# A four-layer spectral mixing kernel: channels written out, the second product in two parts, and a forward transform of sums and differences

## The chip, the cores and the metric

One core of a Trainium2 chip runs the whole program. The metric is the device time in microseconds, the median of the runs of one kernel. The kernel runs in fp32 throughout.

## The reference

The input x has the shape (B, N, C, S) = (8, 8, 11, 384): batch, node, channel, signal. Four layers of the same form follow each other, each with its own complex mask of 384 x 384 for every node j and channel c. Cut to what matters, a layer is:

```
g    = groupnorm(x)                        # 32 groups of 12 along S, over nodes, channels
sig  = fft(g, axis=-1)
mask = softmax(|km|, axis=-2) * exp(1j * angle(km))
prod = sig[:, :, None] * conj(sig)[:, None]
corr = mean(irfft(prod[..., :half], n=S))
sm   = einsum('bics,jcst->bijct', sig, mask)   # first product
tm   = einsum('bjct,jcst->bjcs', sig, mask)    # second product
entangled = cos(pol) * irfft(sig * sm) + sin(pol) * irfft(sig * tm)
mix  = exp(-0.5 * ((corr - mean) / std) ** 2)
x    = x + sum_j(mix * entangled + (1 - mix) * g) / N
```

The softmax runs over the rows of a mask, so each of the 352 masks (8 nodes, 11 channels, 4 layers) has to be turned, normalised and turned back before it is used.

## The kernel before

The program is one block per engine, with semaphores set and awaited by hand; the order on every engine is the order in which its block is written. Work is cut into tiles, one per mask: tile t = ((layer * 11 + channel) * 8 + j). SyncE loads a mask of 1152 KB (`raw`, eight buffers). A tile then passes through the engines over several steps: ScalarE squares it (`take_squares`, L418), GpSimd adds real and imaginary squares (`sum_squares`, L513), TensorE turns the sum into `QT` (`transpose_squares`, helper line L641), ScalarE takes the inverse magnitude by a logarithm and an exponential (`inverse_magnitude`, L425 and L427), VectorE makes magnitudes and their maximum (`magnitudes`, L908 and L911), ScalarE the exponentials (`exponentials`, L433), GpSimd the weights `wT` (`weights`, L519 and L521). TensorE turns weights and mask into the PSUM tiles `WR` and `IS`, and VectorE makes the natural mask `En` (`mask_natural`, L920 and L921) and the transposed one `Et` (L925 and L930). From `En` TensorE makes the first product (`products_sm`, L681), which VectorE multiplies by the other signal `zspread` (`products`, L951) and GpSimd sums over j (L535). From `Et` and the scaled signal `szT` TensorE makes the second product (`products_tm`, L703): after every four tiles, in steps 2 and 6 of a channel, 96 instructions in one go. Each of four tiles fills 16 of a group of 32 PSUM rows.

Every engine has a function `step(base, j, ...)`, and step j of a channel (layers, channels and steps count from 0) works on tile j for the products and on tiles j+1 to j+6 for what comes ahead of them. So the engines are chained: `magnitudes` on VectorE stands ahead of `mask_natural`, that ahead of `copy_z` in odd steps, and so on.

The signal for `products` takes a way through DRAM: GpSimd scales it (`scaled_signal`, L528), TensorE turns two nodes of it at a time (`turn_z`, after the first product of the odd steps, L641), VectorE copies them out of PSUM (`copy_z`, L937 and L938), SyncE writes them to `z_rows` and reads them back spread over the partitions (`spread_z`, L362 and L367). SyncE's one queue holds the mask loads too; each waits until its buffer's old `Et` is made.

A channel is finished in the next one: in step 1 TensorE's `finish_smears` (L778 and L783), VectorE's `finish_smears` (L964 and L970) and GpSimd's `finish_sum` (L540, `Yt`); in step 2 `finish_y` on TensorE (L792, the inverse transform) and `finish_x` on VectorE (L981 to L983). Statistics of the new x follow in steps 3, 4 and 6.

Channels go in pairs, rows 0 to 63 of the partitions for the even, 64 to 127 for the odd one, and both signals of a pair are transformed at once during the odd channel before them: GpSimd normalises (`normalise`, L566 and L568, step 1), TensorE turns (`fetch_x`, step 3) and multiplies by the transform's table (`fetch_sig`, L768, 24 instructions in step 4 and 12 in step 5), ScalarE copies the result to `sig_even` and `signext` (L466 and L467). The signal lies folded in memory: the second half of the samples runs backwards.

In a layer the head comes first (means, variances, mixing factors, the first pair's transform), then a hardware loop of five pairs of channels, then the last channel written out. The loop's body holds two channels, so a layer jumps back four times. To make all passes alike, the first channel of a layer finishes an empty one: x has an unused row ahead for that.

Of the kernel before, what the change touches and what calls it, by code (L numbers as in the profile page):

```python
# [30 lines left out]
LAYERS = 4  # L31
# [20 lines left out]
ADDS = N - 1  # L52
TINY = 1e-17
# [20 lines left out]
def constants():  # L74
# [23 lines left out]
    dft = np.stack([np.cos(ang), -np.sin(ang)], 1)[folded(s)].reshape(SCH, P, 2, S).transpose(1, 0, 2, 3)  # L98
# [10 lines left out]
def smear_layers(nc, x, masks, pols, means, stds, const_d, dft_d, idft_d, out):  # L109
    ctx = ExitStack()  # L110
    with ctx:
# [19 lines left out]
        Et = sb("Et", P, 4, 2, SCH, HALF)  # L131
# [13 lines left out]
        xall = sb("xall", P, PAIRS + 1, S)  # L145
        scr = sb("scr", P, PIECE, S)
        xn = scr[:, 1, :]
        gmean = sb("gmean", P, G)
        gsum = sb("gsum", P, PAIRS + 1, G)
        gtmp = scr[:, 0, 0:PAIRS * G].rearrange("p (c g) -> p c g", g=G)  # L150
        gtot = sb("gtot", P, G)
        m2 = sb("m2", P, PAIRS + 1, G)
# [13 lines left out]
        dft = sb("dft", P, SCH, 2, S)  # L166
# [88 lines left out]
        centred = sem("centred")  # L255
        gmean_ready = sem("gmean_ready")
# [20 lines left out]
        class Tally:  # L277

            def __init__(self, before, per_pair, after):
                self.before, self.per_pair, self.after, self.n, self.base = before, per_pair, after, 0, 0

            def layer(self, l):
                self.start = self.n
                self.base = self.first = l * (self.before + C // 2 * self.per_pair + self.after) + self.start
                self.n = 0

            def pair(self, pair):
                assert self.n == self.before, (self.n, self.before)  # L290
                self.base, self.n = self.first + self.before + pair * self.per_pair, 0

            def pairs_done(self):
                assert self.n == self.per_pair, (self.n, self.per_pair)
                self.base, self.n = self.first + self.before + C // 2 * self.per_pair, 0

            def end(self):
                assert self.n == self.after, (self.n, self.after)
# [5 lines left out]


# [12 lines left out]
        def prologue(step):  # L318

            for g in range(-AHEAD, 0):  # L320
                step(0, g)

# [10 lines left out]
        def _(eng):  # L333
# [12 lines left out]
            for h, rows in enumerate(HALVES):  # L346
                eng.dma_start(xall[rows, 1:1 + PAIRS - h, :],
                              x.rearrange("b i c s -> (b i) c s")[:, h::2, :]).then_inc(consts_loaded, 16)
            for j in range(1, 4):
                load(0, 0, j)  # L350
            eng.dma_start(dft[:, :, :, :].rearrange("p a b s -> p (a b s)"), dft_d).then_inc(tables_loaded, 16)
# [25 lines left out]
            for l in range(LAYERS):  # L377
                if l > 0:
                    refill(l, 0, l * C)
                spread_z(l * C, 0)  # L380
                with eng.Fori(0, C // 2) as pair:
                    it = l * C + pair * 2
                    refill(l, pair * 2 + 1, it + 1)
                    spread_z(it + 1, 0)
                    refill(l, pair * 2 + 2, it + 2)
                    spread_z(it + 2, 0)
# [6 lines left out]
            eng.wait_ge(x_final, past((C + 1) * LAYERS))  # L393
            for h, rows in enumerate(HALVES):
                eng.dma_start(out.rearrange("b i c s -> (b i) c s")[:, h::2, :],
                              xall[rows, 1:1 + PAIRS - h, :]).then_inc(stored, 16)
# [8 lines left out]
        def _(eng):  # L405
# [30 lines left out]
            def step(base, j, fetch=None, f=None, odd_copies=None):  # L436
# [3 lines left out]
                if j in (4, 5) and fetch is not None:  # L440
                    fetch_sig(fetch, f, j - 4, 0)
                if j == 4 and odd_copies is not None:
                    eng.wait_ge(Yt_ready, past(f + 1))
# [14 lines left out]
            def fetch_sig(fetch, f, part, at):  # L458

                eng.wait_ge(sig_psum, past(2 * fetch + part + 1))  # L460
                if part == 0:
                    eng.wait_ge(Yt_ready, past(f + 1))
# [11 lines left out]
            with eng.Fori(0, LAYERS) as l:  # L474
# [16 lines left out]
                fetch_sig(l * FETCHES, l * (C + 1) - 1, 0, 0)  # L491
                fetch_sig(l * FETCHES, l * (C + 1) - 1, 1, 512)

                def channel(c, fetch, odd_copies):
                    it = l * C + c
                    for j in range(N):
                        step(it * N, j, fetch, it + l, odd_copies)

                with eng.Fori(0, C // 2) as pair:
                    channel(pair * 2, None, l * FETCHES + pair + 1)  # L500
                    channel(pair * 2 + 1, l * FETCHES + pair + 1, None)
                channel(C - 1, None, None)
# [3 lines left out]
        def _(eng):  # L506
# [30 lines left out]
            def finish_sum(f):  # L537

                eng.wait_ge(u_ready, f + 1)
                eng.tensor_tensor(Yt[:, :, :], Yt[:, :, :], tail[:, :, 1, :], ALU.add).then_inc(Yt_ready, 1)  # L540

            def mix_rows(c, l, f):

                eng.wait_ge(mix_ready, l + 1)
                eng.wait_ge(t1_psum, past(f + 1))
# [9 lines left out]
            def normalise(f, pair, l, before):  # L555
# [5 lines left out]
                v = by_group(xn)  # L561

                def spread(a):
                    return a.unsqueeze(2).to_broadcast([P, G, GE])

                eng.tensor_tensor(v, by_group(xall[:, pair + 1, :]), spread(mean[:, :]), ALU.subtract).then_inc(centred, 1)  # L566
                eng.wait_ge(centred, before + 1)
                eng.tensor_tensor(v, v, spread(rstd[:, :]), ALU.mult).then_inc(xn_ready, 1)  # L568

            def deviations(row, it):  # L570

                eng.wait_ge(gmean_ready, it + 1)
                v = by_group(scr[:, 0, :])
                eng.tensor_tensor(v, by_group(xall[:, row, :]), gmean[:, :].unsqueeze(2).to_broadcast([P, G, GE]),
                                  ALU.subtract).then_inc(dev_made, 1)
                eng.wait_ge(dev_made, it + 1)
                eng.tensor_tensor(v, v, v, ALU.mult).then_inc(dev_ready, 1)

            def step(base, j, it=None, f=None, par=None, next_signal=None, row=None, fetches=None, next_pair=None, l=None, before=None):
# [606 lines left out]
```

## Time and profile before

| | |
|---|---|
| median of 3 runs | 2720.8 us (2717.53 to 2725.47) |
| the profiled execution | 2733.77 us, span 2732.0 us |
| mean granted TensorE clock | 0.963 |
| busy: TensorE | 2392.8 us, 88% |
| busy: ScalarE | 2291.7 us, 84% |
| busy: VectorE | 2146.7 us, 79% |
| busy: GpSimd | 2142.4 us, 78% |
| TensorE's weight loads | 2269.6 us, 83% |
| moved by DMA | 536.11 MB, 196 GB/s |

The span runs from the first to the last instruction; the execution's own time has a little around it. A busy share is a mean over the span. PE is TensorE, PEld its weight loads, DVE is VectorE, ACT ScalarE, POOL GpSimd, SP SyncE. A matmul in fp32 is shown as two instructions. Rows of stretches give the stretch and its length in us, then the busy us (and instructions) of PE, PEld, DVE, ACT and POOL, the granted clock, the DMA share and GB/s. "[2.30 <-DMA zspread<-z_rows]" behind a row says that the engine stood idle for 2.30 us ahead of it, until that transfer; "issue" means that the profile shows nothing that it waited for.

### The profile page before, as it was taken

To read this page: it belongs to the slowest core of one execution; us is meant where nothing else is said; L and a number is where in the kernel's file an instruction comes from. 1 tells how busy PE (TensorE), PEld (TensorE's weight loads), DVE (VectorE), ACT (ScalarE), POOL (GpSimd) and SP (SyncE) were. 2 spreads that over 40 slices of the span, in tenths; PEclk is the share of its full clock that TensorE was granted. 3 is DMA by queue.
4 is the path that set the end of the run, shared out by engine and by line. 5 is a ranking of instruction groups with operands and counts; after the bars stand their busy time and mean duration, and the time that the engine had idled before them with its cause. 6 is when DMAs were issued, how large, how long until landed. Compare 5 with 4: busy or idle time off the path is not lost. (4 is left out here: it accounts for less than half of the span.)

```text
span 2732.0 us, 74284 instructions
## 1 busy us (share of the span) xinstructions
PE 2392.8 (88%) x24740; PEld 2269.6 (83%) x24740; DVE 2146.7 (79%) x5629; ACT 2291.7 (84%) x3468; POOL 2142.4 (78%) x1951
## 2 busy tenths in 40 slices
PE   3899899999699989999869898898986988999897
PEld 3888888888688888888868888888886888888897
DVE  5778787788687878878868887787876877878786
ACT  4889898898588888889949888898985988988897
POOL 2779788788487888888848887787884877878886
PEclk8999999999899999999989999999998999999999
DMA  5666666666366666666636666666663666666664
GB/s 185 199 197 217 191 213 209 201 213 202 120 210 189 216 199 204 210 197 213 204 116 210 198 213 199 197 218 196 209 202 121 210 197 204 209 198 214 190 210 149
DMA packets 291946, 536.11 MB, mean 196 GB/s; under 512 B 17128, under 2 KB 153704, under 8 KB 291432
## 3 DMA queue, kind: packets, MB, share of 16 engines
q1 hardware_dynamic: 291560, 531.00, 62.8%
q8 instruction: 238, 3.90, 0.6%
q14 instruction: 148, 1.21, 0.1%
HBM read 495.07 MB, written 35.86 MB: 194 GB/s over the span
## 5 line engine op out<-in xcount | busy, mean ns | idle before, releaser
L513 POOL TENSOR_TENSOR qsum<-squares 128x1152 f32<-128x1152 f32 x357 | 752.2, 2107 | 101.4 <-ACT squares L418 100.5
L418 ACT ACTIVATE squares<-raw 128x2304 f32<-128x2304 f32 x358 | 756.0, 2112 | 2.4 <-POOL qsum L513 2.4
L433 ACT ACTIVATE expT<-expT,negk 128x384 f32<-128x384 f32 x1065 | 644.2, 608 | 103.7 <-DVE negk L911 100.8
L519 POOL TENSOR_TENSOR wT<-wT,expT 128x768 f32<-128x768 f32 x355 | 649.7, 1830 | 78.1 <-ACT expT L433 76.6
L908 DVE CUSTOM_DVE_ANT_0 expT<-QT,wT 128x384 f32<-128x384 f32 x1065 | 533.1, 550 | 92.7 <-ACT wT L427 79.1
L425 ACT ACTIVATE wT<-QT,tiny 128x1152 f32<-128x1152 f32 x356 | 432.8, 1216 | 175.0 <-PE QT L641 173.1
L681 PE MATMUL IS<-En,sig_even 128*128 128x193 f32 x2304 | 460.2, 353 | 119.6 <-DVE prod L951 57.9
L681 PEld LDWEIGHTS IS<-En,sig_even 128*128 128x128 f32 x2304 | 404.3, 203 | 146.7 <-issue 146.7
L641 PE MATMUL QT<-cst,qsum 128*128 128x128 f32 x3204 | 423.3, 279 | 22.1 <-DVE kmax L908 11.9
L427 ACT ACTIVATE wT<-wT 128x1152 f32<-128x1152 f32 x356 | 414.8, 1165 | 11.3
L641 PEld LDWEIGHTS QT<-cst,qsum 128*128 128x128 f32 x3204 | 373.0, 145 | 31.7 <-issue 23.4
L930 DVE TENSOR_TENSOR Et<-IS,wT 128x579 f32<-128x579 f32 x353 | 267.6, 758 | 145.6 <-PE IS L641 141.4
L681 PE MATMUL IS<-En,sig_odd 128*128 128x193 f32 x1920 | 347.6, 330 | 10.2 <-DVE prod L951 9.2
L641 PE MATMUL IS<-cst,raw 128*128 128x128 f32 x2118 | 303.2, 279 | 38.8 <-DVE zrow L938 37.8
L681 PEld LDWEIGHTS IS<-En,sig_odd 128*128 128x128 f32 x1920 | 309.4, 189 | 23.9 <-issue 23.8
L641 PEld LDWEIGHTS IS<-cst,raw 128*128 128x128 f32 x2118 | 283.0, 212 | 54.4 <-DVE zrow L938 52.9
L641 PE MATMUL WR<-cst,raw 128*128 128x128 f32 x2124 | 311.7, 283 | 0.0
L535 POOL TENSOR_TENSOR acc<-acc,prod 128x386 f32<-128x386 f32 x308 | 291.8, 948 | 14.8 <-DVE prod L951 13.8
L641 PE MATMUL WR<-cst,wT 128*128 128x128 f32 x2124 | 247.2, 252 | 42.2 <-DVE Et L925 40.2
L641 PEld LDWEIGHTS WR<-cst,raw 128*128 128x128 f32 x2124 | 282.4, 213 | 0.0
L920 DVE SCALAR_TENSOR_TENSOR En<-raw,WR 128x579 f32<-128x579 f32 x353 | 267.6, 758 | 2.4
L921 DVE TENSOR_TENSOR En<-raw,WR 128x579 f32<-128x579 f32 x353 | 265.0, 751 | 0.0
(142 smaller groups left out, 3166.1 us busy)
## 6 DMA issues: line engine op xcount, KB each, us to landing
raw<-L_knowledge_mask SPq DMA_DIRECT2D x358, 1152.0 KB, 7.4
zspread<-z_rows SPq DMA_DIRECT2D x352, 193.0 KB, 3.4
z_rows<-zrow SPq DMA_DIRECT2D x352, 96.5 KB, 3.1
dft<-dft_table SPq DMA_DIRECT2D x1, 1152.0 KB, 16.4
xall<-x SPq DMA_DIRECT2D x1, 576.0 KB
out<-xall SPq DMA_DIRECT2D x1, 576.0 KB, 4.9
cst<-consts_table SPq DMA_DIRECT2D x1, 516.0 KB
xall<-x SPq DMA_DIRECT2D x1, 480.0 KB
```

Source lines behind the costliest of these rows:

```text
L418: eng.activation(squares[:, :, :], raw[:, j % RAW, :, :], ACT.Square).then_inc(squares_ready, 1)
L425: eng.activation(w, QT[:, :, 0:S], ACT.Ln, bias=tiny2[:, 0:1]).then_inc(ln_done, 1)
L427: eng.activation(w, w, ACT.Exp, scale=-0.5).then_inc(rinv_ready, 1)
L433: e = eng.activation(a, a, ACT.Exp, bias=negk[:, j % 4, k:k + 1], accum_out=zsum[:, j % 4, k:k + 1])
L513: eng.tensor_tensor(qsum[:, j % 2, :, :], v[:, :, :, 0], v[:, :, :, 1], ALU.add).then_inc(qsum_ready, 1)
L519: eng.tensor_tensor(w[:, 0:2, :], w[:, 0:2, :], e[:, 0:2, :], ALU.mult)
L535: eng.tensor_tensor(a, a, prod[:, :, :], ALU.add).then_inc(acc_done, 1)
L641: return eng.transpose(out, in_, cst[0:k, 0:k])
L681: last = eng.matmul(SM, sigs[par][:, m, (1 - ri) * BI:(3 - ri) * BI], En[:, j % 2, ri, m, :], start=(m == 0 and ri == 0), stop=(m == SCH - ...
L908: eng.tensor_tensor_reduce(expT[:, j % 2, k, :], QT[:, k, 0:S], wT[:, j % 4, k, :], 1.0, 0.0, ALU.mult, ALU.max, kmax[:, j % 4, k:k + 1]). ...
L920: eng.scalar_tensor_tensor(En[:, j % 2, 0, :, :], v[:, :, 0:HALF, 0], TINY, WN, ALU.add, ALU.mult)
L930: eng.tensor_tensor(Et[:, j % 4, 1, :, :], IM, w, ALU.mult).then_inc(Et_ready, 1)
```

## The change

Three things are changed.

1. The loop over pairs goes: all eleven channels of a layer stand one after the other in the program; the loop over the four layers stays. Channel numbers are constants, and what belongs to "the channel before" is left out in the first channel of a layer, with x's unused row.
2. The second product of four tiles is made in two parts of 48 instructions: the first 97 columns in the step in which all 96 stood, the other 96 columns at the end of the step after it. `Et` gets a fifth slot for that, and the copies of `tm` move from steps 3 and 7 to step 4 and to step 0 of the next channel. `mask_natural` waits for a piece of the product in four steps rather than two.
3. The forward transform of a real signal is made from sums and differences of its two halves: cosines need only the 193 sums, sines the 191 differences. `normalise` gets two more operations, and TensorE multiplies with two blocks of 128 rows for each part in place of three: 24 instructions for 36. The table has four rows of 384 instead of six.

```diff
+ETSLOT = (0, 1, 2, 3, 4, 1, 2, 3)
...
-    dft = np.stack([np.cos(ang), -np.sin(ang)], 1)[folded(s)].reshape(SCH, P, 2, S).transpose(1, 0, 2, 3)
+    dft = np.zeros((P, 4, S))
+    dft[:, 0] = np.cos(ang)[:P]
+    dft[:REST, 1] = np.cos(ang)[P:HALF]
+    dft[REST:, 2] = -np.sin(ang)[1:S // 2 - P]
+    dft[:, 3] = -np.sin(ang)[S // 2 - P:S // 2]
...
-        Et = sb("Et", P, 4, 2, SCH, HALF)
+        Et = sb("Et", P, TMJ + 1, 2, SCH, HALF)
...
+        fore, back = scr[:, 1, 0:HALF], scr[:, 1, HALF:2 * HALF]
+        xn = bass.AP(fore.tensor, fore.offset, [fore.ap[0], (HALF + 1, 2), (1, S // 2)])
+        xf = sb("xf", P, S)
...
 # SyncE
-                spread_z(l * C, 0)
-                with eng.Fori(0, C // 2) as pair:
-                    it = l * C + pair * 2
-                    refill(l, pair * 2 + 1, it + 1)
-                    spread_z(it + 1, 0)
-                    refill(l, pair * 2 + 2, it + 2)
-                    spread_z(it + 2, 0)
+                for c in range(C):
+                    spread_z(l * C + c, 0)
+                    if c < C - 1:
+                        refill(l, c + 1, l * C + c + 1)
...
 # GpSimd, normalise
-                eng.tensor_tensor(v, v, spread(rstd[:, :]), ALU.mult).then_inc(xn_ready, 1)
+                eng.tensor_tensor(xn_groups, xn_groups, by_half(rstd), ALU.mult).then_inc(xn_made, 1)
+                eng.wait_ge(xn_made, before + 1)
+                eng.tensor_tensor(xf[:, 0:HALF], fore, back, ALU.add)
+                eng.tensor_tensor(xf[:, HALF:S], fore[:, 1:S // 2], back[:, 1:S // 2], ALU.subtract).then_inc(xn_ready, 1)
...
 # TensorE
+            def products_tm_piece(j, piece, n):
+                at = TM0 + piece * WIDE
+                for k in range(SCH):
+                    for ri in range(2):
+                        for g in range(TMJ):
+                            jg = j - TMJ + 1 + g
+                            a = (1 - ri) * B
+                            last = eng.matmul(WR[g * TMCOLS:g * TMCOLS + 2 * B, at:at + n], szT[:, k, jg, a:a + 2 * B],
+                                              Et[:, ETSLOT[jg], ri, k, piece * TMP:piece * TMP + n],
+                                              start=(k == 0 and ri == 0), stop=(k == SCH - 1 and ri == 1))
                 return last
...
-                    if it is not None and (j + 1) % TMJ == TMJ - 1:
-                        products_tm(t + 1, j + 1, it * TMH + (j + 1) // TMJ).then_inc(tm_psum, 1)
+                    if it is not None and j % TMJ == TMJ - 2:
+                        products_tm(t + 1, j + 1, it * TMH + j // TMJ).then_inc(tm_psum, 1)
+                    if it is not None and j % TMJ == TMJ - 1:
+                        products_tm_piece(j, 1, HALF - TMP).then_inc(tm_psum, 1)
...
-                if j == 1:
-                    finish_smears(it, 1 - par)
-                if j == 2:
-                    finish_y(f, 1 - par)
+                if j == 1 and c > 0:
+                    finish_smears(it, 1 - c % 2)
+                if j == 2 and c > 0:
+                    finish_y(it, 1 - c % 2)
...
-                        for k in range(SCH):
-                            last = eng.matmul(IS[:, a:a + P], dft[:, k, ri, m * P:(m + 1) * P],
-                                              xT[:, k, :], start=(k == 0), stop=(k == SCH - 1))
+                        for k in range(2):
+                            last = eng.matmul(IS[:, a:a + P], dft[:, 2 * ri + k, m * P:(m + 1) * P],
+                                              xT[:, ri + k, :], start=(k == 0), stop=(k == 1))
...
-                with eng.Fori(0, C // 2) as pair:
-                    even_signal(l * FETCHES + pair + 1)
-                    channel(pair * 2, 0, None)
-                    odd_signal(l * (C // 2) + pair + 1)
-                    channel(pair * 2 + 1, 1, l * FETCHES + pair + 1)
-                even_signal(l * FETCHES + FETCHES)
-                channel(C - 1, 0, None, True)
+                for c in range(C):
                     it = l * C + c
...
                     for j in range(N):
-                        step(it * N, j, it, it + l, par, fetch, last)
+                        step(it * N, j, it, c, l * FETCHES + c // 2 + 1 if c % 2 == 1 else None, c == C - 1)
...
 # VectorE, step
-                    mask_natural(t + 1, j + 1, 0 if it is None else it * TMH + (j + 1) // TMJ)
+                    mask_natural(t + 1, j + 1, 0 if it is None else it * 2 * TMH + {0: 0, 3: 1, 4: 2, 7: 3}.get(j, 0))
                 if it is not None:
-                    if j % TMJ == TMJ - 1:
-                        copy_tm(j // TMJ, it, f)
+                    if j == 0 and c > 0:
+                        copy_tm(1, it - 1)
+                    if j == TMJ:
+                        copy_tm(0, it)
```

## Rows read from the trace of the kernel before

**Rows 1.** Busy time by engine in stretches of layer 1: ten channels, odd, jumped-to, plain.
```profile
794.60:1373.80 579.20, 527.01 (x5556) 502.26 (x5555) 468.70 (x1224) 510.54 (x770) 481.93 (x439) 0.98 0.67 206
1144.30:1201.20 56.90, 53.49 (x577) 51.32 (x576) 47.48 (x123) 51.75 (x82) 48.65 (x46) 1.00 0.68 209
1201.20:1260.50 59.30, 52.64 (x538) 49.79 (x537) 46.40 (x122) 50.46 (x74) 47.53 (x44) 0.94 0.65 201
1317.50:1373.80 56.30, 49.73 (x537) 47.08 (x536) 45.93 (x121) 49.89 (x73) 47.03 (x42) 1.00 0.67 211
```

**Rows 2.** Waits of the whole span: us in total, times, longest us.
```profile
DVE prod L951 <- DMA zspread<-z_rows: 71.9, 82, 2.4
...
PE IS L681 <- issue: 49.6, 16, 3.3
...
DVE acc L951 <- DMA zspread<-z_rows: 43.5, 28, 3.2
```

**Rows 3.** Timeline of VectorE in the plain channel: start us, us, instruction, idle before.
```profile
1316.22 0.21 DVE L938 COPY zrow<-WR 48x65 f32<-48x65 f32 x1
...
1326.18 0.62 DVE L951 SCALAR_TENSOR_TENSOR acc<-IS,mixcol,zspread 128x386 f32<-128x386 f32 x1 [2.30 <-DMA zspread<-z_rows]
...
1345.38 0.21 DVE L938 COPY zrow<-WR 48x65 f32<-48x65 f32 x1
...
1355.67 0.62 DVE L951 SCALAR_TENSOR_TENSOR prod<-IS,mixcol,zspread 128x386 f32<-128x386 f32 x1 [2.28 <-DMA zspread<-z_rows]
...
1359.44 0.21 DVE L938 COPY zrow<-WR 48x65 f32<-48x65 f32 x1
...
1367.92 0.62 DVE L951 SCALAR_TENSOR_TENSOR prod<-IS,mixcol,zspread 128x386 f32<-128x386 f32 x1 [0.33 <-DMA zspread<-z_rows]
```

**Rows 4.** Timeline of VectorE in steps 1 and 2 of layer 2's first channel.
```profile
1418.07 0.69 DVE L964 TENSOR_TENSOR shared<-sig_odd,IS 128x512 f32<-128x512 f32 x1
...
1419.28 0.75 DVE L920 SCALAR_TENSOR_TENSOR En<-raw,WR 128x579 f32<-128x579 f32 x1
...
1424.86 0.16 DVE L911 TENSOR_REDUCE negk<-kmax 128x3 f32<-128x3 f32 x1
...
1427.68 0.79 DVE L920 SCALAR_TENSOR_TENSOR En<-raw,WR 128x579 f32<-128x579 f32 x1
```

**Rows 5.** Timeline of the head of layer 2: a row of 192 elements, the transform.
```profile
1394.10 0.36 DVE L1087 TENSOR_TENSOR scr<-scr,rstd 128x192 f32<-128x192 f32 x1
...
1398.68 6.06 PE L768 MATMUL IS<-shared,dft 128*128 128x128 f32 x36 [0.82 <-DVE xj L1107]
```

**Rows 6.** Timelines: the second product and step 3 (plain channel), step 7 (odd channel).
```profile
1340.40 2.19 PE L703 MATMUL WR<-Et,szT 128*16 128x97 f32 x96
...
1344.10 0.35 DVE L956 COPY tmall<-WR 128x194 f32<-128x194 f32 x1
...
1345.17 0.28 DVE L937 COPY zrow<-IS 48x128 f32<-48x128 f32 x1 [0.72 <-PE WR L641]
...
1199.78 0.28 DVE L937 COPY zrow<-IS 48x128 f32<-48x128 f32 x1 [0.41 <-PE WR L641]
```

**Rows 7.** Timeline of TensorE in step 4 of the odd channel.
```profile
1174.53 2.94 PE L768 MATMUL IS<-shared,dft 128*128 128x128 f32 x24 [0.81 <-DVE Et L930]
```

**Rows 8.** Groups by line, whole span: count, busy us, mean ns, idle before.
```profile
L521 POOL TENSOR_TENSOR wT<-wT,expT 128x193 f32<-128x193 f32 x355 | 212.4, 598 | 0.0
```

**Rows 9.** Timelines of GpSimd and TensorE in steps 1 to 3 of the odd channel.
```profile
1155.68 0.73 POOL L540 TENSOR_TENSOR Yt<-Yt,shared 128x256 f32<-128x256 f32 x1 [2.71 <-DVE Yt L970]
...
1168.75 0.35 POOL L528 TENSOR_TENSOR szT<-sig_odd,zinv 128x72 f32<-128x72 f32 x1
...
1170.48 0.27 PE L641 MATMUL IS<-cst,szT 128*48 128x128 f32 x1
```

**Rows 10.** Timeline of VectorE around the first trip of layer 2.
```profile
1406.95 0.21 DVE L938 COPY zrow<-WR 48x65 f32<-48x65 f32 x1
...
1415.68 0.62 DVE L951 SCALAR_TENSOR_TENSOR acc<-IS,mixcol,zspread 128x386 f32<-128x386 f32 x1 [3.21 <-DMA zspread<-z_rows]
```

## What was predicted

> **What bounds the kernel now.** I first cut the span where `mask_transposed_im` starts on a channel's first mask and compared channels of one layer [rows 1]. In the ten channels behind a layer's first, TensorE is busy 91% of the time, ScalarE 88%, the others 81 to 83%: time is lost between engines, not on one. A channel that follows a jump back of the pair loop takes 59.3 us at a mean clock of 0.94, an odd one 56.9 and the plain even one behind the loop 56.3 us, both at 1.00. Jumped-to and plain channel do nearly the same work.
>
> Then I read who waits. At 16 places, which are the jumps back (4 in each of 4 layers), TensorE waits about 3.1 us for nothing that the profile shows, and VectorE waits 71.9 + 43.5 = 115.4 us in all for `zspread`, the scaled signal on its way through DRAM [rows 2].
>
> Third I followed that way through the plain channel: from the end of `copy_z` (its second copy starts at the time shown and takes 0.21 us) to the product that needs it. Three of the four trips are 1316.43 to 1326.18, 1345.59 to 1355.67 and 1359.65 to 1367.92 us: 9.75, 10.08 and 8.27, mean 9.37, each with VectorE waiting at its end [rows 3]. Four of them fill 37.5 of the channel's 56.3 us; the other 18.8 lie between a product and the next copy. So copy z, to DRAM and back, multiply, copy the next is the loop that closes last in a plain channel. ScalarE is the next floor: 510.5 us busy in ten channels [rows 1], 51.1 each.
>
> **The change, part by part.** The sum is made against the profiled execution (2733.8 us, of which 1.8 lie outside its span of 2732.0). The median of the three runs is 2720.8, 0.5% lower, so gains are taken off the median times 0.995. Less than 0.3% (8 us) cannot be told from no change.
>
> *Written-out channels.* The 16 jumps go; the 3 of the layer loop stay. One is worth 59.3 - 56.3 = 3.0 us. That this is no more than the wait, though the clock is low behind it, I read so: a late start gives the z trip time. 16 x 3.0 = 48 us. Bounds: 2 each if the plain channel's lacking work (one copy on ScalarE, one turn of z) explains the rest (32), 3.1 each if just the wait counts (50).
>
> *No empty finish in a layer's first channel.* Until now steps 1 and 2 of channel 0 finish a channel that isn't there. On VectorE `finish_smears` stands ahead of `mask_natural` from 1418.07 to 1419.28, and `finish_x`, with its wait for `finish_y` on TensorE, from 1425.02 (the end of `negk`) to 1427.68 [rows 4]. Behind `mask_natural` are `copy_z` and the products that TensorE waits for. That is 1.2 + 2.7 = 3.9 us a layer; I take 3.5, since the z trip will then wait a little. 14 us; bounds 6 (half, less a trip's wait) and 16. The statistics and deviations that go too lie in later steps, behind z's waits, and count as nothing.
>
> *The folded transform in the head.* 36 matmul instructions take 6.06 us; 24 take 4.04, and the first two thirds come 1.35 us earlier. Against it VectorE makes two more sums ahead of them, 0.36 us each by a row of 192 elements [rows 5]. 0.6 us remain on the first part, up to 1.3 on the second; 0.8 x 4 = 3 us, bounds 0 and 5. The table is a third smaller; its load lies beside the start-up and counts as nothing.
>
> *The second product in halves, even channels.* 96 small matmuls hold TensorE 2.1 us at the end of steps 2 and 6 [rows 6]; now steps 2, 3, 6, 7 end with 1.05 us each. Steps 3 and 7 so begin 1.05 us earlier on TensorE, and the copy of `tm` (0.35 us) no longer stands ahead of `copy_z`. In step 3 VectorE waits 0.72 us there for the turned z, in step 7 of the channel shown 0.41 [rows 6]. So `copy_z` comes 0.35 + 0.72, at most 1.05, and 0.35 + 0.41 = 0.76 us earlier: 1.8 us of the 18.8 go. The copies of `tm` and the later halves move to steps 4 and 0, into the waits for z (2.28 and 2.30 us, [rows 3]); without that cover a copy costs 0.35 us on VectorE and a half 1.05 us on TensorE, each twice a channel. The later half has no wait of its own, and the fifth `Et` slot keeps what it still reads. The least is nothing, if a trip just waits longer; I take 1.1, nearer to the rows. 24 x 1.1 = 26 us (0 to 43).
>
> *Transform and halves in odd channels.* The first 24 matmul instructions of `fetch_sig` take 2.94 us behind a wait of 0.81 us for `Et` [rows 7]. A third goes, 0.98 us, and half as much in step 5; but the moved half of 1.05 us now stands in that wait. The price is on GpSimd: two more sums of 193 and 191 elements, 0.60 us each by a row of 193 [rows 8], in step 1 behind `weights`. GpSimd runs almost unbroken from 1155.68, where VectorE's `Yt` frees it, to the scaled signal at 1168.75 to 1169.10, which TensorE turns at 1170.48 [rows 9]. The slack is 1.4 us; TensorE comes 1.05 earlier and GpSimd 1.2 later, so the turn will wait 0.9 us for GpSimd and step 3 gains nothing in odd channels. Queued behind the two sums are `mix_rows`, the scaled signal, the sum over j and the squares; only the scaled signal is short of slack. Left are 0.8 us in step 4, 0.4 in step 5 and 0.76 in step 7: 1.9. The least is a loss of 0.4, if only GpSimd's lateness shows. I take 1.3, nearer to the rows: 20 x 1.3 = 26 us (-8 to 38).
>
> *Sum.* 48 + 14 + 3 + 26 + 26 = 117, on the median 116: **2604 us**. All low ends give 30 off (2691), all high ends 152 (2569).
>
> *The trip itself* keeps its two transfers and its queue. In the head, where little else moves, it takes from 1407.16 to 1415.68, 8.5 us [rows 10], against 9.4 in a channel that moves 211 GB/s [rows 1]. On a line through these, 4% more bytes per us lengthen a trip by 0.04 us, or 6 us in 176 trips. The Trainium skill, page "DMA: Bandwidth & Descriptors", section "Latency and other measured facts", has the HBM access latency grow from 0.2 us on average to 2 us at high load. It speaks against this change, and the trace agrees in direction; by it the sum would be 2610, by the shown lengths alone 2604.
>
> **The rivals.**
> - *The trip takes the halves back.* If each product still waits for z until the same moment, channels run at 56.3 and 56.9 us and 48 + 14 + 3 = 65 remain: **2656 us**. For it: the plain channel's products wait for z. Against it: `copy_z` waits for TensorE too, so the trip's start can move.
> - *The trip at its shortest.* At 8.27 us each a channel would be 4 x 8.27 + 17.0 = 50.1, under ScalarE's 51.1; ten channels then give 511 for 579.2, and 272 + 17 come off: **2433 us** at the end of this road. For it: the 10.08 may be a chance meeting with mask loads. Against it: mask loads go out in pairs right behind each z load, on the same queue.
> - *Slower: the trip grows*, as its transfers meet mask loads that are issued closer together. The channels of today average 57.9 us; with 17.0 us of other work, and 17 us gained in head and first channel, the balance is at (57.9 + 0.4 - 17.0) / 4 = 10.3 us a trip. At 10.6 us it is 0.3 x 4 x 40 = 48 us more: **2769 us**. For it: one of three trips stands at 10.08. Against it: the two others.
> - *The jumps' cost comes back*, if straight code also waits for instructions: 117 - 48 = 69, **2652 us**. Against it: the plain channel is straight code behind the loop and runs at 56.3.
>
> **How the numbers follow.** The forecast, with its own range of 2570 to 2635: 0.60. The halves taken back or the jumps' cost returning, around 2654: 0.24. The trip near its shortest, under 2555: 0.09. No change: 0.03. Slower: 0.04. Leaving out the last two, most of the shortest trip and some of the second case, the range is **2555 to 2662**. Faster 0.93, same 0.03, slower 0.04.
>
> **What would show it.** No 3 us wait of TensorE between channels and a full clock through all of them; even channels at 55.2 and odd ones at 55.6 us; 24 matmul instructions a fetch, in about 2.0 and 1.0 us; `copy_z` of step 3 without its wait for TensorE in even channels; the turn of z waiting for GpSimd in step 3 of odd ones. The prediction is wrong if trips average under 8.5 or over 10 us, or if ScalarE's waits for `QT` end so that it runs through.

## The result, and the profile after

| | before | after |
|---|---|---|
| median | 2721.8 us (4 runs, 2717.5 to 2725.5) | 2611.1 us (4 runs, 2607.2 to 2612.6) |
| ratio | | 0.9592, 95% interval 0.9574 to 0.9610 |
| profiled span, granted clock | 2732.0 us, 0.963 | 2610.8 us, 0.978 |

The change saves 110.6 us; forecast were 116 (2604 us). The executions of one kernel lie 5 to 8 us apart here and up to 27 us in the experiments (2602.4 to 2628.9), and a profile shows a single one. So in what follows the size of a part comes from medians, and a profile says where it lies.

The stretches of layer 1 again, between starts of `mask_transposed_im`: us, busy us (instructions) of PE, PEld, DVE, ACT and POOL, clock, DMA share, GB/s. Ten channels, an even one, two odd ones.

```profile
761.96:1317.80 555.84, 518.28 (x5494) 487.11 (x5493) 475.87 (x1224) 509.56 (x770) 485.96 (x449) 0.99 0.69 214
1039.02:1092.64 53.62, 50.18 (x539) 47.09 (x538) 47.00 (x122) 50.48 (x74) 47.99 (x44) 1.00 0.71 222
1092.64:1149.54 56.90, 52.96 (x566) 49.83 (x565) 49.22 (x123) 51.55 (x82) 49.39 (x48) 1.00 0.67 210
1206.16:1261.89 55.73, 52.80 (x566) 49.81 (x565) 46.79 (x123) 51.64 (x82) 49.36 (x48) 1.00 0.69 212
```

Against [rows 1]: ten channels take 555.8 us for 579.2, at full clock. An even channel takes 53.6 for 59.3 where it was jumped to. The odd ones are of two kinds: one of 55.7, as forecast (55.6), and one of 56.9, no shorter than before. The long one has 2.4 us more of VectorE's busy time for the same 123 instructions.

The waits of the whole span: us in total, times, longest us.

```profile
ACT wT L425 <- PE QT L644: 77.1, 117, 1.6
...
DVE prod L946 <- DMA zspread<-z_rows: 68.1, 71, 2.9
...
DVE acc L946 <- DMA zspread<-z_rows: 35.5, 38, 2.6
...
ACT squares L418 <- POOL qsum L509: 23.8, 21, 2.4
```

TensorE's 16 waits of 3.1 us at the jumps [rows 2] are gone. VectorE still waits 68.1 + 35.5 = 103.6 us for z, for 115.4 before. Over all trips at whose end VectorE stands idle for over 0.05 us, whatever the profile names as the cause, the mean from the end of `copy_z` to the product is 8.81 us (134 of them) after and 8.79 (132) before, worked out from the starts and ends of L932 and L946, and of L938 and L951. Over those alone that the rows above put down to the transfer it is 8.93 (109) and 8.85 (110). The trip did not change.

VectorE in step 3 of a long and of a short odd channel:

```profile
1431.73 0.28 DVE L931 COPY zrow<-IS 48x128 f32<-48x128 f32 x1 [0.96 <-PE WR L644]
...
1432.74 0.53 DVE L992 TENSOR_REDUCE gsum<-xall 64x32 f32<-64x384 f32 x1
1433.31 2.98 DVE L1002 TENSOR_SCALAR gmean<-gsum 128x32 f32<-128x32 f32 x1
1436.21 0.75 DVE L924 TENSOR_TENSOR Et<-IS,wT 128x579 f32<-128x579 f32 x1
...
2073.43 0.64 DVE L1002 TENSOR_SCALAR gmean<-gsum 128x32 f32<-128x32 f32 x1
2073.99 0.75 DVE L924 TENSOR_TENSOR Et<-IS,wT 128x579 f32<-128x579 f32 x1
```

GpSimd in the first of these channels, then (last two rows) in the second:

```profile
1431.80 2.10 POOL L509 TENSOR_TENSOR qsum<-squares 128x1152 f32<-128x1152 f32 x1
1433.87 1.83 POOL L515 TENSOR_TENSOR wT<-wT,expT 128x768 f32<-128x768 f32 x1
1435.65 0.60 POOL L517 TENSOR_TENSOR wT<-wT,expT 128x193 f32<-128x193 f32 x1
1437.64 0.35 POOL L524 TENSOR_TENSOR szT<-sig_odd,zinv 128x72 f32<-128x72 f32 x1 [1.39 <-DVE zinv L894]
...
2071.93 2.10 POOL L509 TENSOR_TENSOR qsum<-squares 128x1152 f32<-128x1152 f32 x1
...
2074.00 1.84 POOL L515 TENSOR_TENSOR wT<-wT,expT 128x768 f32<-128x768 f32 x1
```

TensorE in the first channel:

```profile
1431.16 0.27 PE L644 MATMUL IS<-cst,szT 128*48 128x128 f32 x1 [0.76 <-POOL szT L524]
...
1437.01 2.05 PE L775 MATMUL IS<-shared,dft 128*128 128x128 f32 x16 [1.40 <-DVE Et L924]
```

The group mean, 32 elements, is busy for 2.98 us in the one channel and 0.64 in the other. It ends at 1436.29, when GpSimd's row of operations without a gap ends (1436.25). `mask_transposed_im` stands behind it, and TensorE's transform waits 1.40 us for that. In the second channel the group mean ends at 2074.07, behind the first GpSimd operation that it met (2074.03). This is so throughout: in this kernel, in the one before and in the five experiments that leave the group mean on VectorE, all 284 of them end 0.03 to 0.06 us behind the end of a GpSimd operation. In 11 of the 20 odd channels the group mean takes 2.8 to 3.0 us, and these channels take 56.88 to 58.93 us, 57.51 in the mean; the nine others take 55.45 to 56.40, mean 55.83. Before the change nearly all odd ones took 1.16 and none over 1.8.

### The profile page after: what moved, and what is told of

Same layout as the page of the kernel before. It is cut to its first block and busy times, and to the rows that moved or that the text cites. A ratio compares the mean times of both kernels' runs of the same rounds, so it can differ in the third digit from the quotient of the medians.

```text
span 2610.8 us, 71240 instructions
## 1 busy us (share of the span) xinstructions
PE 2335.5 (89%) x24356; PEld 2188.2 (84%) x24356; DVE 2156.9 (83%) x5603; ACT 2287.8 (88%) x3468; POOL 2151.1 (82%) x1979
## 5 line engine op out<-in xcount | busy, mean ns | idle before, releaser
L684 PE MATMUL IS<-En,sig_even 128*128 128x193 f32 x2304 | 435.3, 339 | 50.1 <-DVE prod L946 37.4
L684 PEld LDWEIGHTS IS<-En,sig_even 128*128 128x128 f32 x2304 | 381.8, 194 | 78.7 <-issue 78.4
L644 PE MATMUL QT<-cst,qsum 128*128 128x128 f32 x3204 | 416.5, 276 | 22.2 <-DVE kmax L902 11.9
L644 PEld LDWEIGHTS QT<-cst,qsum 128*128 128x128 f32 x3204 | 363.7, 142 | 33.3 <-issue 24.0
## 6 DMA issues: line engine op xcount, KB each, us to landing
z_rows<-zrow SPq DMA_DIRECT2D x352, 96.5 KB, 3.1
```

Of the source, the lines that this page charges most:

```text
L644: return eng.transpose(out, in_, cst[0:k, 0:k])
L684: last = eng.matmul(SM, sigs[par][:, m, (1 - ri) * BI:(3 - ri) * BI], En[:, j % 2, ri, m, :], start=(m == 0 and ri == 0), stop=(m == SCH - ...
```

## The experiments

All ratios are to the kernel before; in brackets stands the 95% interval.

**Written-out channels alone** (with the first channel's empty finish gone). The halves and the new transform are taken out of the changed kernel: both parts in one go, with the copies of `tm` in steps 3 and 7 and four `Et` slots; table, `normalise` and `fetch_sig` as before.

```diff
-                return products_tm_piece(j, 0, TMP)
+                products_tm_piece(j, 0, TMP)
+                return products_tm_piece(j, 1, HALF - TMP)
...
-                        for k in range(2):
+                        for k in range(SCH):
```

> Written-out channels alone, with no empty finish in a layer's first channel; the second product in one part and the transform over three blocks as before. Theory: 16 jumps at 2.9 us and about 3.5 us in each of four first channels go, 2660 us (2652 to 2668), plain channels stay near 56. Rival (straight code pays for its instructions elsewhere): above 2690.

Measured: 2663.2 us, 0.9792 [0.9771, 0.9813], in the theory's window. It saves 59.6 us; the sum had 48 + 14 = 62. The plain channels did not stay near 56: in the profiles they fall from 56.19 to 53.86 us.

**Without the transform of sums and differences** (channels written out, halves).

```diff
-                eng.tensor_tensor(xf[:, 0:HALF], fore, back, ALU.add)
-                eng.tensor_tensor(xf[:, HALF:S], fore[:, 1:S // 2], back[:, 1:S // 2], ALU.subtract).then_inc(xn_ready, 1)
...
-                        for k in range(2):
+                        for k in range(SCH):
```

> The changed kernel without sums and differences: channels written out, second product in two parts. Theory (the two sums on GpSimd make the group mean on VectorE wait 3 us in some odd channels and the turn of z late): faster than the changed kernel, 2580 to 2600 us, odd channels about 55.5, no group mean over 1.3 us. Rival (the fold gives its matmul time, as predicted): slower than the changed kernel, 2625 to 2640.

Measured: 2617.5 us, 0.9621 [0.9599, 0.9643], in neither window. On top of the written-out channels the halves bring 45.7 us, and the transform behind them only 6.4, with overlapping intervals. The theory missed what holds the group mean: without the two sums it still takes 2.3 to 2.8 us in six of the 20 odd channels, which average 56.23 us (56.75 in the changed kernel). With the sums but without the halves, the next run, it takes 2.1 to 2.9 us in eight; with the channels written out alone, 1.9 at most. So either part by itself brings such waits.

**Without the halves** (channels written out, new transform): of the first diff its three upper lines alone.

> The changed kernel with the second product in one part again: channels written out, transform of sums and differences. Theory: the halves are worth about 2.6 us in each of 24 even channels, so 2650 to 2665 us. Rival (the even channels gained from the missing jumps alone, and the halves are idle): within 10 us of the changed kernel, 2611.

Measured: 2660.0 us, 0.9786 [0.9754, 0.9817]. The halves are worth 48.8 us of the changed kernel; the new transform without them 3.3 us, which can't be told from nothing. As the group mean is held in a different number of channels in each of these kernels, its waits are part of both differences.

**The group mean on ScalarE.** It now takes 0.21 to 0.24 us, in step 4.

```diff
-                eng.tensor_scalar(gmean[:, :], gsum[:, at, :], 1.0 / GE, None, ALU.mult).then_inc(gmean_ready, 1)
...
+                if j == 4 and mean_of is not None:
+                    eng.wait_ge(gsum_ready, before + 1)
+                    eng.activation(gmean[:, :], gsum[:, row, :], ACT.Copy, scale=1.0 / GE).then_inc(gmean_ready, 1)
```

> The changed kernel with the group mean of the statistics (128x32) computed by ScalarE in step 4 in place of VectorE in step 3. Theory (VectorE's group mean waits for a gap between GpSimd's operations, 3 us in 11 of 20 odd channels, 1.6 us of each shows): 2592 to 2600 us, all odd channels near 55.7. Rival (the long step 3 has another cause, the trip of z or the fetch): 2608 to 2616 and odd channels still of two kinds.

Measured: 2599.3 us, 0.9556 [0.9530, 0.9581], in the theory's window. An odd channel of it, one of the shortest (they reach 57.24, with a mean of 56.05 for the 55.7 expected):

```profile
1082.42:1137.88 55.46, 52.86 (x566) 49.83 (x565) 46.48 (x122) 51.76 (x83) 49.38 (x48) 1.00 0.68 216
```

Cut at the starts of `mask_transposed_im`, step 3 of the odd channels falls from 9.53 to 7.67 us in the mean, and the next step gives 1.04 of it back (6.91 to 7.95). The two intervals, of this kernel and the changed one, just overlap; with step 3 beside them, some 12 us is what the group mean cost on VectorE, its waits and its own time together.

**The group mean on VectorE, with two sources.**

```diff
-                eng.tensor_scalar(gmean[:, :], gsum[:, at, :], 1.0 / GE, None, ALU.mult)
+                eng.tensor_tensor(gmean[:, :], gsum[:, at, :], per_ge[:, :].to_broadcast([P, G]), ALU.mult)
```

> The changed kernel, the group mean still on VectorE at its place, but as a tensor_tensor with a column of 1/12 in place of a tensor_scalar by a constant. Theory: it is the operation with one source in SBUF and a constant that is held until GpSimd leaves a gap, since it wants the ports of both; with two sources the group mean takes 0.1 to 0.3 us in every channel, step 3 of odd channels falls from 9.5 to about 7.7 us, and the time is that of the group mean on ScalarE, 2596 to 2604. Rival: an operation with two sources in SBUF is held in the same way, the group mean stays at up to 3 us, 2607 to 2614.

Measured: 2617.9 us, 0.9600 [0.9570, 0.9630]: by its group means the rival, though 4 us above the rival's window. The group mean of this kernel, then of the changed one, least, median and longest ns:

```profile
L1004 DVE TENSOR_TENSOR gmean<-gsum,per_ge x40: 635/912/2994, 153.1 to 2582.4; 128x32 f32<-128x32 f32 x40
```
```profile
L1002 DVE TENSOR_SCALAR gmean<-gsum x40: 443/912/3003, 150.9 to 2568.7; 128x32 f32<-128x32 f32 x40
```

Either form is held for up to 3.0 us, so it isn't a matter of the one form.

**The group mean on ScalarE, transform as before the change:** the edits of the second and the fourth experiment together.

> Group mean on ScalarE, and the forward transform as before the change (three blocks a part, 36 instructions, no sums and differences). Theory: with the group mean out of GpSimd's way the fold is worth nothing in the odd channels, whose step 4 is closed by other work, and only the first channels lose (the unfolded run with the group mean on VectorE had 86.8 us there, for 84.0): 4 x 2.9 = 11 us over the 2599.3 of the group mean on ScalarE alone, 2605 to 2613. Rival: the 0.8 + 0.4 us of an odd channel that the sum gave the fold are there once the group mean no longer hides them, 20 x 1.2 = 24 us more: 2625 to 2640.

Measured: 2609.4 us, 0.9589 [0.9557, 0.9622], as the theory had it. Odd channels average 56.08 us without the new transform and 56.05 with it: step 4 gains 0.88 (8.83 to 7.95), step 3 loses 0.99 (6.68 to 7.67), where the turn of z waits for GpSimd.

**The mixing row later,** with the group mean on ScalarE: in all channels, then in odd ones alone.

```diff
-                    if j == 2:
+                    if j == 5:
                         mix_rows(c, l, it)
```
```diff
-                    if j == 2:
+                    if j == (5 if c % 2 == 1 else 2):
                         mix_rows(c, l, it)
```

> Group mean on ScalarE, and GpSimd's mixing row (0.74 us) in step 5 of a channel, no longer in step 2 ahead of the scaled signal. Theory: the 0.76 us that the turn of z waits for GpSimd in step 3 of odd channels is what the fold's two sums cost there; with GpSimd 0.74 us earlier an odd channel falls from 56.05 to 55.3 or 55.5 us: 11 to 15 us off 2599.3, 2583 to 2589. Rival: copy_z of step 3 then waits for something else, and the channel closes where it did: 2596 to 2602.

> Group mean on ScalarE, and the mixing row moved to step 5 in odd channels alone; in the others it stays in step 2. Theory: moved in all channels it gave 0.8 us in each odd channel (56.05 to 55.24) and took 0.7 in each even one (53.60 to 54.34); in odd channels alone it leaves the gain, 20 x 0.8 = 16 us: 2580 to 2588. Rival: the loss of the even channels isn't from their own mixing row but from the odd channel ahead of them, which ends later on another engine; then nothing is left, 2596 to 2602.

Measured: 2601.0 us, 0.9552 [0.9528, 0.9576], in the rival's window, and 2594.9 us, 0.9528 [0.9506, 0.9550], between the two windows. In both, odd channels fall as expected, from 56.05 to 55.24 and 55.32 us: the two sums' place ahead of the scaled signal was what step 3 paid for. In both, even channels (those ahead of a layer's last) rise, from 53.60 to 54.34 and 54.13, although in the second nothing is moved in them. So most of the gain comes back in the next channel. VectorE's waits at the ends of trips rise with it in the second, from 118.7 to 131.6 us. Against the group mean alone neither differs beyond the intervals; against the changed kernel the second is 0.6% shorter.

**TensorE kept busy in the head,** by matmuls of no use in its idle times: 62 calls in the changed kernel, and 39 on top of the last one.

```diff
+            def keep_warm(n):
+                for _ in range(n):
+                    eng.matmul(WR[:, TM0:TM0 + TMP], cst[:, 0:P], cst[:, 0:TMP], start=True, stop=True)
```

> The changed kernel, with matmuls of no use written into TensorE's idle times of each layer's head (62 calls, into the second product's PSUM columns, which are free there). Theory: the head's transform took 5.49 us because it ran at the lower clock level (granted 0.50 to 0.58 there); kept busy, TensorE does the 24 instructions in 3.0 to 4.0 us and the first product behind them in 2.2 instead of 3.34: 1 to 4.5 us a layer, 2593 to 2607. Rival: the transform's pace is not the clock's, or VectorE and the z trip close the head anyway: 2608 to 2614, or more where the extra matmuls run over.

> As the one with the mixing row moved in odd channels alone, and TensorE kept busy in the head with about half the extra matmuls (39 calls, 0.29 us each at the high level, cut to the idle times). Theory: the run with 62 calls had the transform at 2.94 us for 5.49, but its first group of 36 calls alone took 10.37 us in a gap of 5.7 and put everything 4 us back; without that the head gains about 2.5 us a layer, 6 to 10 us: 2571 to 2582. Rival: GpSimd and ScalarE behind the transform close the head, as the longer wait for the scaled signal (2.58 us) hinted: no gain, 2581 to 2590.

Measured: 2620.8 us, 0.9629 [0.9608, 0.9650], and 2596.7 us, 0.9521 [0.9493, 0.9550]: in the first some 10 us lost, as its rival allowed for, in the second nothing gained, above both windows. The head of layer 2, the transform and the first product: in the changed kernel, in that with 62 calls, in that with 39 (there also the second product). Columns as above; the clock is the third from the right.

```profile
1345.05:1350.54 5.49, 5.49 (x24) 5.20 (x24) 3.64 (x13) 2.07 (x8) 0.00 (x0) 0.50 0.00 1
1353.36:1356.70 3.34, 3.34 (x13) 3.25 (x14) 3.26 (x10) 1.81 (x6) 2.17 (x2) 0.63 0.41 59
```
```profile
1350.73:1353.67 2.94, 2.94 (x26) 2.75 (x24) 1.76 (x6) 0.97 (x4) 0.00 (x0) 1.00 0.00 0
1357.84:1362.04 4.20, 4.20 (x13) 4.11 (x14) 3.37 (x10) 1.91 (x6) 2.86 (x2) 0.50 0.34 51
```
```profile
1330.57:1336.06 5.49, 5.49 (x27) 5.49 (x27) 3.64 (x13) 2.07 (x8) 0.00 (x0) 0.51 0.01 1
1338.90:1341.10 2.20, 2.20 (x14) 2.18 (x15) 2.12 (x9) 0.69 (x3) 2.17 (x2) 1.00 0.47 68
1347.90:1352.10 4.20, 4.20 (x13) 4.00 (x14) 2.85 (x9) 1.90 (x6) 3.06 (x3) 0.50 0.92 363
```

The same 24 instructions take 5.49 us at 0.50 (1.2 GHz) and 2.94 at 1.00 (2.4 GHz). With 62 calls the turn of z behind the transform waits 2.58 us for the scaled signal, for 1.44 in the changed kernel, and the first group of calls overran its gap of 5.7 us (7.89 us idle in the changed kernel, less the 2.22 ahead of the group):

```profile
1331.54 10.37 PE L769 MATMUL WR<-cst 128*128 128x97 f32 x72 [2.22 <-issue]
```

With 39 this head's first product ran at full clock 1.1 us faster; but VectorE then waited for z:

```profile
1347.13 0.62 DVE L962 SCALAR_TENSOR_TENSOR acc<-IS,mixcol,zspread 128x386 f32<-128x386 f32 x1 [3.60 <-DMA zspread<-z_rows]
```

In the mean of the four layers the first trip's wait is 3.15 us with 39 calls, for 1.78 in the same kernel without them: time saved in front of the trip is waited out behind it. [rows 10] had 3.21.

**All of them together,** with 62 calls, and both parts of a layer's last second product in step 6.

```diff
+                        if last and j == N - 2:
+                            products_tm_piece(j + 1, 1, HALF - TMP).then_inc(tm_psum, 1)
```

> All of these together: group mean on ScalarE, mixing row later, the head kept busy, and in a layer's last channel both parts of the second product in step 6, as before the change, with the copy of tm in step 7, so that neither stands ahead of the last finish. Theory: 12 us of the group mean, 11 to 15 of the mixing row, 4 to 18 of the head and 1.5 a layer (6) of the last part add up: 2563 to 2585. Rival: only the group mean's 12 us hold, 2595 to 2602.

Measured: 2609.5 us, 0.9587 [0.9566, 0.9608], above both windows. By the runs above the group mean and the mixing row bring 10 us and the 62 calls lose as much; what the last product's place is worth wasn't told apart.

**A lighter way through DRAM,** on top of the mixing row moved in odd channels.

```diff
-                    eng.dma_start(z_d[p % 2, j].rearrange("r (b i) t -> (r b) i t", i=N),
-                                  zrow[(3 * j + 1) * B:(3 * j + 3) * B, :].unsqueeze(1).to_broadcast([2 * B, N, HALF])
+                    eng.dma_start(z_d[p % 2, :, j].rearrange("b r t -> r b t"),
+                                  zrow[(3 * j + 1) * B:(3 * j + 3) * B, :]).then_inc(z_stored, 16)
...
-                                  z_d[p % 2].rearrange("j r q t -> q j r t")).then_inc(z_loaded[p % 2], 16)
+                                  z_d[p % 2].rearrange("b j r t -> b (j r t)").unsqueeze(1).to_broadcast([B, N, 4 * HALF])
```

> As the one with the group mean on ScalarE and the mixing row moved in odd channels alone (2594.9 us), with a lighter way through DRAM: z is written once (12 KB for 96.5 KB a store), and the load repeats each row for the eight nodes, in pieces of 3088 bytes instead of 772. In that kernel VectorE waits 131.6 us for the spread z in all, about 3 trips of 4, of 8.9 us each. Theory: these trips close the channels; if the lighter way takes 0.5 to 1 us less, a channel loses 1.5 to 3 us until ScalarE's 51 us close it, 2490 to 2545. Rival: another engine is right behind, and the waits only change their name, 2570 to 2592. If the trip stays as long, being latency and not bytes, nothing changes, 2590 to 2602.

Measured: 2592.0 us, 0.9528 [0.9502, 0.9554], the same, as its third case had it. The issues of the two kernels (KB each, and where it is known the median us to landing), without and with it:

```profile
zspread<-z_rows SPq DMA_DIRECT2D x352, 193.0 KB, 3.4
z_rows<-zrow SPq DMA_DIRECT2D x352, 96.5 KB, 3.1
```
```profile
zspread<-z_rows SPq DMA_DIRECT2D x352, 193.0 KB
z_rows<-zrow SPq DMA_DIRECT2D x352, 12.1 KB
```

A store of an eighth of the bytes, and a load in a quarter as many pieces, leave the trip where it was: 8.82 us with it and 8.90 without, means over 149 and 143 waited trips. Whether a shorter trip would help stays open, as this one wasn't.

## Why the prediction was right in sum, and where it missed

**Jumps and empty finish: right together, 59.6 for 62, and in part by luck.** All 16 waits went, and the clock in the ten channels is 0.99. How the 59.6 divide can't be told to the us: in the profiles an even channel behind a jump goes from 59.29 to 54.70 us when written out (4.6, not 3.0), but these two profiles lie 83 us apart where the medians lie 59.6. What I left out of a jump is plain, though. In the kernel before, the first product behind it runs at the lower clock, 4.20 us for some 2.2:

```profile
1205.59 4.20 PE L681 MATMUL IS<-En,sig_even 128*128 128x193 f32 x12 [3.16 <-issue]
```

Wait and low clock are about 3.1 + 2.0 us, and written out, step 0 of these channels falls from 10.60 to 5.61; step 1 gives 0.5 back (7.83 to 8.36). I had argued that the low clock costs nothing because a late start gives the z trip time, and took the plain channel as the yardstick; its own z waits (2.30 and 2.28 us, [rows 3]) made it longer than written-out even channels then were. Its third trip averages 9.41 us over the four layers and 8.19 written out; why it is shorter there isn't shown. Against this the first channels gained 1.0 us each in the profile of the written-out channels alone (86.97 to 85.98), where 3.5 were forecast, and 3.0 with all three changes, for 3.5 + 0.8. So, as far as one profile of each tells, the jumps were sized too low and the empty finish too high, and the two misses nearly cancel.

**The halves: under-sized, 46 to 49 for 36.** 26 in even channels and, by the shares of the 1.9 us, 10 in odd ones were forecast. The mechanism is as described. In step 3 of an even channel `copy_z` no longer waits for TensorE ([rows 6] had 0.72):

```profile
1064.07 0.75 DVE L915 TENSOR_TENSOR En<-raw,WR 128x579 f32<-128x579 f32 x1
1064.93 0.28 DVE L931 COPY zrow<-IS 48x128 f32<-48x128 f32 x1
```

The gain is 1.04 to 1.11 us in the mean of all 44 channels, and it isn't in the even ones alone: odd ones go from 57.36 to 56.23 us when the halves come to the written-out channels. The rival that the trip takes the halves back falls with this, and the trips' mean of 8.8 us shows why: with as many trips waited for, they start earlier. My 9.37 was the mean of three trips that happened to be long.

**Transform and halves in odd channels: the step that failed.** Of this term's 26 us the profiles show 20 x (57.20 - 56.75) = 9. What I had described did happen: 16 and 8 instructions a fetch, 16 of them in 2.05 us, and the turn of z waiting 0.76 us for GpSimd's two sums (0.9 forecast). How I shared the term out was wrong: I booked step 3's loss to the halves and 1.2 us of gain to the transform. Measured by itself the transform wins in step 4 what it loses in step 3 (56.05 for 56.08 us), and its worth over the whole is 3.3, 6.4 or 10.0 us by the three pairs of runs, whose intervals overlap in each, for 19 forecast (3 in the heads, 16 here). In the profiles it lies in the layers' first channels, 1.4 to 2.9 us each (85.98 to 84.59, 86.83 to 83.96, 86.66 to 84.75). That and the halves' 46 to 49 for 36 are one miss. In the sum the two nearly cancel, which is luck. What cost 12 us is the group mean, which no step of mine held: I followed `copy_z`, the turn and the transform, and not the one small operation of VectorE between them whose duration depends on GpSimd. With it on ScalarE odd channels gain 1.15 us (57.20 to 56.05), near the 1.3 of the sum, though that kernel is also rid of the 1.16 us that the group mean took before.

That the two engines can block each other is told by the Trainium skill, page "SBUF — State Buffer", section "Who interferes with whom": VectorE and GpSimd share one pair of ports; a VectorE operation in a two-port mode contends for it with GpSimd, and whichever issues first has it for the whole instruction while the other is blocked; a VectorE operation with two sources in SBUF contends with a GpSimd operation that reads SBUF. The trace agrees on the conflict, with all 284 group means ending behind a GpSimd operation and both forms held alike; no run here shows which mode the first form is in. On the turn it differs: a group mean that has begun may be passed over at the end of a GpSimd operation (1433.90) and wait for two more that began after it; there the measurement counts. Why it gets its turn there in one channel (2074.0) and not in the other stays open. The sign was there before the change: for the same 32 elements the group mean took 1.16 us in odd channels and 0.25 to 0.62 in the others.

**The transform in the head: 0.57 us for 2.0.** In layer 2 the 24 instructions took 5.49 us, not two thirds of 6.06, since the 6.06 had been one part at 1.2 and one at 2.4 GHz: granted 0.69 over that stretch, and 1.00 in the product behind it. The shorter transform ended before the clock rose, and the product behind it ran 3.34 us for 2.20. The four heads agree: 5.05 to 5.49 us for 6.06 to 6.82, with a product of 3.04 to 3.81 for 2.20. The runs with the head kept busy show the clock's part. With 62 calls the transform takes 2.94 us in every layer, but the product behind it 4.20; with 39 the product takes 2.20 in every layer, but the transform 4.22 to 5.49, and the z trip behind it takes the gain. A head at full clock throughout wasn't measured.

**Not costed: the layer's end.** The later half of the second product and its copy now stand ahead of the last `finish_smears`:

```profile
1319.09 1.19 PE L708 MATMUL WR<-Et,szT 128*16 128x96 f32 x48
1320.75 1.15 PE L785 MATMUL IS<-mixB,tmall 128*128 128x128 f32 x8 [0.48 <-DVE tmall L951]
```

From the last `mask_transposed_im` ahead of it, at 1317.80, to L785 are 2.95 us, for 1.04 before (1373.76 to 1374.80): 1.9 us in each of four layers. I named the steps to which the half and the copy move, but not the channel that has no next one.

**The load of the DMA.** By the line through two trips, all trips together were to grow by 6 us. They average 8.79 us at 196 GB/s over the span and 8.81 at 205, so between these two loads no growth shows. The Trainium skill, page "DMA: Bandwidth & Descriptors", section "Latency and other measured facts", has the HBM access latency grow at high load; this step of 5% shows nothing of that.

## What to carry to other kernels

VectorE's wait for GpSimd showed here not as idle time but inside the operation's own busy time: compare the shortest and the longest duration of one operation on equal shapes before following the chain of waits. Before pricing work that is handed to a busy engine, follow everything behind it on that engine and ask who has slack for it; a stage that gains 0.9 us and another that loses 1.0 in the same channel are worth nothing. A yardstick for "the same work without the stall" must itself be free of waits, and the clock behind a stall belongs to its price.

## What was not expected of the hardware

- An operation of VectorE on 32 elements took 0.19 to 3.00 us, by what GpSimd was doing. ScalarE did it in 0.21 to 0.24 us each time.
- After an idle stretch of 3.16 us TensorE's next stretch was granted 0.50; a product of 2.2 us took 4.20.
- The way through DRAM takes 8.8 to 8.9 us with 96.5 KB a store or 12.1 KB, in pieces of 772 bytes or 3088.
